# Layer 0's attention follows the neighbour search by three steps instead of four, on one core

### What does this kernel compute?

```python
h = jnp.maximum(_layernorm(x, axis=-1), 0.0)
x = x + gat(h, adj, weight, weight_a1, weight_a2)      # one head
h = jnp.maximum(_layernorm(x, axis=-1), 0.0)
x = x + gat(h, adj, W, a)                              # four heads of 32
return x
# gat: Wh = h @ W; e = leaky_relu(f_src[i] + f_dst[j], 0.2); softmax of e over the
# neighbours of i; out[i] = sum over j of alpha[i, j] * Wh[j]
```

### What does the change do?

LAG and TABLE_LAG fall by one, so pair g-3 is attended in step g; for that the packing of pair g-1 now follows its listing within the same step. The passes of the stream move one step earlier, but for the last, so each still sees as many pairs as before; the passes after the stream see one pair more. Within a step, TensorE turns and projects later among the folds, sends rows of the next pair back ahead of the sum, and sums at the end of the step. The order of ScalarE and VectorE follows.

The constants, the passes, and the steps of ScalarE and TensorE, whole:

```diff
@@ -33,8 +33,8 @@
 L0_BUFS = 3
 EARLY_BUFS = 2
 TAIL_BUFS = 6
-LAG = 4
-TABLE_LAG = 5
+LAG = 3
+TABLE_LAG = 4
 SLOPE = 0.2
 EPS = 1e-5
 BIG = 1e30
@@ -53,10 +53,10 @@
 Pass = namedtuple("Pass", "step first tiles slot slots")
 
 OCT = 2 * QUAD
-STREAM_PASSES = [Pass(16, 0, OCT, 0, 1), Pass(17, OCT, OCT, 0, 1), Pass(19, 2 * OCT, OCT, 0, 1),
-                 Pass(22, 3 * OCT, OCT, 0, 1), Pass(24, 3 * OCT, OCT, 1, 1), Pass(25, 4 * OCT, OCT, 0, 1),
-                 Pass(26, 2 * OCT, OCT, 1, 1), Pass(27, 10 * QUAD, QUAD, 0, 2), Pass(28, OCT, OCT, 1, 1),
-                 Pass(29, 11 * QUAD, QUAD, 0, 2), Pass(30, 4 * OCT, OCT, 1, 1), Pass(31, 12 * QUAD, QUAD, 0, 2)]
+STREAM_PASSES = [Pass(15, 0, OCT, 0, 1), Pass(16, OCT, OCT, 0, 1), Pass(18, 2 * OCT, OCT, 0, 1),
+                 Pass(21, 3 * OCT, OCT, 0, 1), Pass(23, 3 * OCT, OCT, 1, 1), Pass(24, 4 * OCT, OCT, 0, 1),
+                 Pass(25, 2 * OCT, OCT, 1, 1), Pass(26, 10 * QUAD, QUAD, 0, 2), Pass(27, OCT, OCT, 1, 1),
+                 Pass(28, 11 * QUAD, QUAD, 0, 2), Pass(29, 4 * OCT, OCT, 1, 1), Pass(31, 12 * QUAD, QUAD, 0, 2)]
 
 
 class Count:
@@ -796,51 +796,47 @@
                 nc.scalar.activation(std[:, 0:2], mean_var[:, :, 1], ACT.Sqrt, bias=eps_col[:, 0:1])\
                     .then_inc(std_ready, 1)
 
-            def stream_step(g, b, steady, folding=True):
+            def stream_step(g, folding):
 
 
                 a = g - LAG
-                attending = steady or a >= 0
-                if steady or a >= 1:
-                    residual(0, a - 1, (b - 1) % 2)
-                if steady or g >= 2:
-                    distances(g - 2)
-                if steady or a >= 1:
+                if a >= 1:
+                    residual(0, a - 1, (a - 1) % 2)
+                if a >= 0:
+                    exps(0, a)
+                if a >= 1:
                     deviations(a - 1)
-                    relu_pair(a - 1, a - 1, a + 1, not steady and a == 1)
-                if attending:
-                    exps(0, a)
+                    relu_pair(a - 1, a - 1, a + 1, a == 1)
+                if a >= 0:
+                    if a >= 1:
+                        act.wait_ge(sums_ready, a)
+                    weigh(a)
+                if a >= 1:
+                    copy_ht(a - 1, a == 1)
+                note_lists(g - 1)
+                if folding and g > 1:
+                    copy_code(g + 1, (g + 1) % 2, 0, True)
+                if a >= 1:
+                    copy_table(a - 1, a - 1)
+                distances(g - 1)
+                if a >= 0:
+                    weigh_packed(a)
                 if g - 1 in at_step:
                     early_exps(at_step[g - 1])
-                if steady or a >= 1:
-                    copy_ht(a - 1, not steady and a == 1)
-                    copy_table(a - 1, a - 1)
-                if folding and g > 1:
-                    copy_code(g + 1, 1 - b % 2, 0, True)
-                if steady or g >= 2:
-                    store_picks(g - 2)
-                if attending:
-                    if steady or a >= 1:
-                        act.wait_ge(sums_ready, a)
-                    weigh(a)
-                note_lists(g - 1)
-                if attending:
-                    weigh_packed(a)
-                if steady or a >= 1:
+                store_picks(g - 1)
+                if a >= 1:
                     store_table(a - 1)
-                if steady or a + 1 >= 0:
+                if a + 1 >= 0:
                     act.wait_ge(picks_stored, a + 2)
-                    load_picks(a + 1, a + 1, (b + 1) % 2, steady or a + 1 >= 2)
+                    load_picks(a + 1, a + 1, (a + 1) % 2, a + 1 >= 2)
                 if folding:
-                    copy_code(g + 1, 1 - b % 2, 1, True)
+                    copy_code(g + 1, (g + 1) % 2, 1, True)
 
             act.wait_ge(empty_row_stored, 32)
             for g in range(1, NG):
-                stream_step(g, g % 2, False, g + 1 < NG)
-            residual(0, NG - LAG - 1, 1)
+                stream_step(g, g + 1 < NG)
+            residual(0, NG - LAG - 1, (NG - LAG - 1) % 2)
             early_exps(stream - 1)
-            distances(NG - 2)
-            store_picks(NG - 2)
             note_lists(NG - 1)
             distances(NG - 1)
             store_picks(NG - 1)
@@ -1056,41 +1052,37 @@
                     fold(n // (2 * QUARTERS), n % (2 * QUARTERS), n >= 2 * QUARTERS)
             pe.wait_ge(q_tab_ready, NQ)
 
-            def stream_step(g, b, steady, folding=True):
+            def stream_step(g, folding):
                 a = g - LAG
-                if folding and g > 1:
+                first = folding and g > 1
+                if first:
                     fold(g + 1, 0)
-                if steady or a >= 0:
-                    send_back(a, b, 1)
-                if folding and g > 1:
                     fold(g + 1, 1)
-                if steady or g >= 2:
-                    owner_info(g - 2)
-                if folding and g > 1:
                     fold(g + 1, 2)
-                if steady or a >= 1:
-                    turn(a - 1, not steady and a == 1)
-                if folding and g > 1:
+                if a >= 1:
+                    turn(a - 1, a == 1)
+                if first:
                     fold(g + 1, 3)
-                if steady or a >= 1:
-                    project(1, a - 1, not steady and a == 1)
+                if a >= 0:
+                    send_probs(a, a % 2, 1)
+                if a >= 1:
+                    project(1, a - 1, a == 1)
                 if folding:
                     fold(g + 1, 4)
+                spans(g - 1)
+                if folding:
                     fold(g + 1, 5)
-                if steady or a >= 0:
-                    send_probs(a, b, 1)
+                owner_info(g - 1)
                 if folding:
                     fold(g + 1, 6)
-                if steady or a >= 0:
+                    fold(g + 1, 7)
+                if a + 1 >= 0:
+                    send_back(a + 1, (a + 1) % 2, 1)
+                if a >= 0:
                     sum_rows(0, a)
-                if folding:
-                    fold(g + 1, 7)
-                spans(g - 1)
 
             for g in range(1, NG):
-                stream_step(g, g % 2, False, g + 1 < NG)
-            send_back(NG - LAG, (NG - LAG) % 2, 1)
-            owner_info(NG - 2)
+                stream_step(g, g + 1 < NG)
             spans(NG - 1)
             owner_info(NG - 1)
             for a in range(NG - LAG, NG):
```

```diff
@@ -1910,24 +1876,17 @@
 
             def last_lists():
 
-                packs = Packing(NG - 2)
+                packs = Packing(NG - 1)
+                list_pair(Listing(NG - 1, 1))
                 packs.take_spans()
                 packs.take_ends()
                 packs.map_pick()
                 packs.take_info()
-                list_pair(Listing(NG - 1, 1))
-                for m in range(NG - 2, NG):
-                    if m == NG - 1:
-                        packs = Packing(m)
-                        packs.take_spans()
-                        packs.take_ends()
-                        packs.map_pick()
-                        packs.take_info()
-                    packs.ranks()
-                    packs.places()
-                    packs.own_keys()
-                    packs.packed_keys()
-                    packs.packed_indices()
+                packs.ranks()
+                packs.places()
+                packs.own_keys()
+                packs.packed_keys()
+                packs.packed_indices()
 
             def last_attention(a, last_norm):
```

More of the change, by code:

```diff
@@ L1768, in stream_step @@
                 a, p = g - LAG, g % 2
-                listing, packing, attending, norming = g >= 1, g >= 2, a >= 0, a >= 1
-                lists, packs, norm = Listing(g - 1, 1 - p), Packing(g - 2), Norm(a - 1)
+                attending, norming = a >= 0, a >= 1
+                lists, packs, norm = Listing(g - 1, 1 - p), Packing(g - 1), Norm(a - 1)
                 summing = g - 1 in at_step
@@ L1775, in stream_step @@
                     add_direct(a)
-                if listing:
-                    lists.split_first()
+                lists.split_first()
                 first_codes_of(g, p, 0)
-                if packing:
-                    packs.take_spans()
[L1781 to L1784, removed]
+                lists.rest_after(0)
                 first_found(g, p, 0)
@@ L1787, in stream_step @@
                     after = add_packed(0, a)
-                if listing:
-                    lists.split_rest(1)
+                lists.split_rest(1)
+                if attending:
+                    after = leaky(0, a, after)
+                lists.rest_after(1)
+                if attending:
+                    after = mask(0, a, after)
+                drop_first(g, p, 0)
+                lists.split_rest(2)
+                if attending:
+                    after = row_max(0, a, after)
```

(78 more changed lines are left out.)

### Where does the old version spend its time?

One profiled execution on the slowest core, in us unless ns is written; L12 is line 12 of the kernel. 1 busy time (PEld: TensorE's weight loads), 2 busy tenths in 40 slices (PEclk: granted clock), 3 DMA queues, 4 the chain that ended last, 5 costly groups with the idle time before them and its releaser, 6 DMA issues.

```text
span 1154.7 us, 17647 instructions
## 1 busy us (share of the span) xinstructions
PE 849.0 (74%) x4400; PEld 619.5 (54%) x4400; DVE 712.1 (62%) x3443; ACT 594.0 (51%) x1746; POOL 654.2 (57%) x663
## 2 busy tenths in 40 slices
PE   2785797787877787787778778786345278888886
PEld 0452254455455454565455555455345278888786
DVE  7234457656764667657764777766623766666675
ACT  2772356766676667666666656765433122221221
POOL 1000543444345457574557777777776777777773
PEclk9886568888888878878887887876576586666777
DMA  9999999999999999999999999992122233333331
GB/s 297 417 340 368 408 400 402 405 382 399 407 386 399 386 399 401 393 388 372 408 405 389 382 377 386 402 347 46 40 46 60 43 72 71 69 72 72 72 77 45
DMA packets 86432, 324.21 MB, mean 281 GB/s; under 512 B 16862, under 2 KB 41793, under 8 KB 53568
## 3 DMA queue, kind: packets, MB, share of 16 engines
q1 hardware_dynamic: 49328, 277.65, 60.9%
q0 software_dynamic: 20544, 37.49, 12.6%
q10 hardware_dynamic: 16464, 7.98, 2.7%
HBM read 316.02 MB, written 12.85 MB: 285 GB/s over the span
## 4 chain that ended last, share of the span: by engine, by line
PE 24%; DMA 22%; POOL 20%; issue 12%; ACT 11%; DVE 8%; SPq 2%; ACTq 1%; POOLq 0%; DVEq 0%
DMA ring<-adj 21%; PE ps_code L1044 10%; POOL shared L575 8%; POOL ring L575 7%; PE ps_sum L974 3%; PE ps_sum L979 3%; POOL shared L542 2%; ACT shared L728 2%; POOL ring L561 1%; PE ps_sum L970 1%; ACT shared L665 1%; PE ps_h L934 1%; ACT code_sb L691 1%; ACT turned_dist L784 1%; PE ps_sum L976 1%
## 5 line engine op out<-in xcount | busy, mean ns | idle before, releaser
L542 POOL DMA_INDIRECT shared<-table,idx_all x320 | 320.6, 1002 | 374.2 <-DVE idx_all L1730 281.5
L1044 PE MATMUL ps_code<-ring,fold_w 128*128 128x512 fp8e5 x1024 | 346.3, 471 | 104.5 <-DMA ring<-adj 96.2
L1044 PEld LDWEIGHTS ps_code<-ring,fold_w 128*128 128x128 fp8e5 x1024 | 105.3, 115 | 244.1 <-issue 200.4
L561 POOL DMA_INDIRECT early_buf<-table,idx_all x96 | 107.2, 1117 | 34.5 <-issue 27.1
L1675 DVE COPY keys<-ps_h 128x2 f32<-128x2 f32 x32 | 5.1, 160 | 193.1 <-PE ps_h L1003 193.1
L575 POOL DMA_INDIRECT shared<-table,idx_all x100 | 99.7, 997 | 34.5 <-issue 34.5
L575 POOL DMA_INDIRECT ring<-table,idx_all x88 | 85.4, 970 | 26.8 <-issue 26.8
L705 ACT ACTIVATE pick<-shared 128x1024 f32<-128x1024 uint8 x64 | 67.1, 1048 | 62.1 <-PE ps_sum L979 62.1
L979 PE MATMUL ps_sum<-shared,pick 128*128 128x128 f32 x384 | 75.5, 330 | 26.1 <-ACT shared L738 26.1
L713 ACT ACTIVATE score<-score 128x34 f32<-128x34 f32 (+3 forms) x64 | 17.2, 269 | 148.0 <-DVE score L1311 147.7
L954 PEld LDWEIGHTS ps_move<-prob,pick 128*128 128x128 f32 x512 | 80.1, 232 | 24.5 <-DVE prob L1345 18.8
(11 more groups left out here) (224 smaller groups left out, 2003.3 us busy)
## 6 DMA issues: line engine op xcount, KB each, us to landing
ring<-adj SPq DMA_DIRECT2D x256, 1024.0 KB
shared<-table,idx_all POOLq DMA_INDIRECT x420, 2.6
table<-tab ACTq DMA_DIRECT2D x16, 264.0 KB, 15.1
out<-x_sb SPq DMA_DIRECT2D x32, 128.0 KB, 2.0
table<-tab ACTq DMA_DIRECT2D x27, 132.0 KB, 10.0
ring<-table,idx_all POOLq DMA_INDIRECT x124, 2.6
early_buf<-table,idx_all POOLq DMA_INDIRECT x96
table<-tab SPq DMA_DIRECT2D x5, 132.0 KB, 2.1
```

The source lines that it names most:

```text
L542: nc.gpsimd.indirect_dma_start(to, None, tables[0][0:N, :], bass.IndirectOffsetOnAxis(ap=idx_all[:, 2 * m + s, k:k + 1], axis=0), bounds_c ...
L561: nc.gpsimd.indirect_dma_start(early_rows(e)[:, k, t, :], None, tables[1][0:seen * 2 * P, :], bass.IndirectOffsetOnAxis(ap=idx_all[:, p.fi ...
L1044: done = nc.tensor.matmul(ps_code[:, s, :], fold_w[:, fold, :], ring8[:, slot, k, :, 0], start=(fold == 0), stop=(fold == FOLDS - 1))
```

### What were the times without the change?

| | before |
|---|---|
| median of three runs | 1158.11 us (1157.5 to 1161.3) |
| profiled execution's own time | 1156.41 us |
| its span | 1154.7 us |
| granted TensorE clock, mean of the span | 0.77 |
| busy: TensorE, VectorE, ScalarE, GpSimd | 849.0, 712.1, 594.0, 654.2 us |
| moved by DMA | 324.21 MB, mean 281 GB/s |

### What did the forecast say?

It took adjacency loads to bound the stream until about 780 us and GpSimd's gathers to bound what follows. With the stream unchanged and late gathers 16 us earlier, 1158 - 16 = 1142 us, range 1130 to 1158 us.

### Faster or slower?

Run time went up by 4.0%.

| | before | after |
|---|---|---|
| median of four runs | 1157.8 us (1157.07 to 1161.3) | 1204.22 us (1196.44 to 1212.11) |
| ratio to before | | 1.0395, 95% interval 1.0313 to 1.0477 |
| profiled execution's own time, and span | 1156.41, 1154.7 us | 1196.44, 1194.7 us |
| last fold of the stream starts | 782.6 us | 829.0 us |
| first late gather starts | 896.2 us | 933.6 us |

The change made the kernel 4% slower. In the profiled executions the stream of adjacency rows ends 46.4 us later; between it and the late gathers 9.0 us are gained (113.6 to 104.6 us); what follows is 2.6 us longer: 40.0 us together, as the profiled execution of after was the fastest of its four. The medians lie 46.4 us apart; that this is also what the stream lost is chance.

The account below looks back on a forecast made before the run.

Parts of the forecast that it names:

- the longer chain within a step: In each stream step of some 24 us, packing moved behind VectorE's wait of about 6 us was expected to fit.
- the ring of four loads: Adjacency loads in the stream: four in flight were expected to cover TensorE's waits.
- the stream would end where it did: Adjacency stream, bound by its loads until about 780 us: no change in its end expected.
- the right way to lose: In the stream, a step outlasts its loads by 1 us, 28 us over 28 steps: 1170 us; chance of slower 0.12.
- The gain behind the stream: After the stream, late gathers were to start near 880 us instead of 896.2 us, 16 us earlier.
- The count of gathers: GpSimd behind the stream: 32 gathers before the last rows land, 24 left taking 31 us.
- GpSimd has no slack there: Behind the stream, gathers were said to fill GpSimd's time, one starting every 1.30 us.
- the start: GpSimd's chain of gathers behind the stream was to start at about 807 us.

Follow-up runs that it names:

- three edits of order: Changed kernel with TensorE's sum ahead of sending back, VectorE's packing info ahead of a pass's totals, ScalarE's next picks loaded before storing this step's: 1198.86 us.

### Why was the prediction wrong?

The prediction was 1142 us, faster by 16 us; measured were 1204.22 us, slower by 46.4 us (ratio 1.0395, 1.0313 to 1.0477).

**What failed.** It said that the longer chain within a step would fit, that the ring of four loads would cover TensorE's waits, and that the stream would end where it did. It judged the chain by busy shares, under 78 us of 100 for every engine, and by the 6 us that VectorE waited in each step (29.6 us in five waits from 650 to 760 us; 24.4 us in four up to 750 us). Neither tells the length of a chain that goes through all engines and closes on itself. The stream's last fold starts at 829.0 us instead of 782.6. At the 390 GB/s of the kernel before a load of 1 MB takes 2.7 us, so a ring of four covers a single stall of some 11 us, an estimate; it gives nothing back where one step after the other is longer than its loads.

**The main cause of the measured outcome.** The new order closes a chain through a step that no load is part of. From one residual to the next, the 11 steps with a pass (gathers of layer 1, with exponentials and products) took 27.9 us in the mean, where the kernel before took 24.4 us; the 16 others took 23.7 us for 23.1 us. The chain goes: packing of this step, loading of the picks (the matrices that route packed values to their rows), rows of the next pair sent back, sum, residual, norm, turn (a transpose on TensorE), and, behind the turn on TensorE, the fold, probabilities, projection and fold that stand ahead of the next spans. The link that matters is the last: the turn waits for the norm of the pair just summed, and everything behind it on TensorE waits too, though of that only the projection needs the turn. With the turn put behind the last matmuls of the packing and the projection behind the last fold of the step, and ScalarE's copies moved to match, the same work took 1166.65 us (1.0070 of before, 1.0046 to 1.0094): 37.6 of the 46.4 us came back. TensorE's wait for adjacency rows rose from 27.5 back to 104.8 us, its wait for the rows to turn fell from 146.2 to 6.4 us, and the steps took 25.0 us with a pass and 23.6 us without. Turn, projection and copies were moved together, and their shares are not known. The Trainium skill, "TensorE: Matmul & The Clock Gate", section "Step-by-step: what each phase is for", says that only weight loads are pulled ahead and the matmuls stay in program order. The trace agrees: the changed kernel's turn of 731.38 us takes 0.44 us, and the fold behind it starts at 731.82 us, as the turn ends; from 160 to 830 us the turn waited 56.2 us in 26 steps for its rows, up to 2.5 us.

**What of the chain it had seen.** It did name the right way to lose, a step that outlasts its loads with the packing at its end and the sum held back, but priced it at 1 us a step and 28 us in all, with a chance of 0.12; the stream lost 46.4 us. The term was mis-sized most in the steps with a pass, which carried its exponentials and products in the ring: 3.5 us a step, some 39 us over the stream, against 0.6 us a step and 10 us in the others. With the packing's info (whose the packed entries are) taken ahead of the products the kernel took 1190.82 us, so about 13 us were theirs, a size that the spread between executions (9 us there, 16 us in the changed kernel) leaves rough.

**The gain behind the stream.** Expected 16 us, measured 9.0 (113.6 to 104.6 us from the last fold to the late gathers). The count of gathers was right: 32 stand between the first and the last rows of the stretch, 42.4 us (859.33 to 901.77), and the 24 left take the 31 us that they were given. That GpSimd has no slack there holds by their pace of 1.30 us, though the prediction took it from a window of 650 to 750 us, in the stream, where 71 gathers at that pace fill 92 us. What missed is the start. GpSimd of the changed kernel around it:

```profile
854.33 1.00 POOL L561 DMA_INDIRECT early_buf<-table,idx_all  x1 [0.30 <-issue]
859.33 1.00 POOL L561 DMA_INDIRECT ring<-table,idx_all  x1 [4.00 <-DMA table<-tab]
...
900.77 1.00 POOL L542 DMA_INDIRECT shared<-table,idx_all  x1 [0.30 <-issue]
902.08 1.00 POOL L561 DMA_INDIRECT ring<-table,idx_all  x1 [0.31 <-issue]
```

The gather of 859.33 us waits 4 us for a store of the layer 1 table and starts 30.3 us after the last fold, where 24.4 us were assumed. The gathers ahead of it already end 26.3 us after that fold (855.33 us), where the kernel before had them done after 20.6 us. The last step has no loads, and its chain still takes 23.7 us from one loading of the picks to the next (831.30 to 855.02 us).

**The clock.** The granted clock fell from 0.77 to 0.715, and it makes TensorE's part of the ring longer: the four matmuls of a fold take 1.71 us at the lower level, 1.2 GHz (at 708.07 us of the changed kernel), against 0.92 us at 2.4 GHz (at 732.36 us of the kernel before). So it adds to the loss, but can't be the whole of it: two orders of the changed kernel ran at 0.721 to 0.730 and at 0.716 to 0.738 and took 1198.86 and 1166.65 us. How much of the loss would be gone at the clock of before was not isolated: the run meant to lower the clock of the kernel before, by eight more matmuls in a step, raised it to 0.806 and took 1170.13 us. VectorE's work isn't the cause either: it was busy for 751.6 us in the changed kernel and 750.0 us with the turn later.

**What stays open.** With the turn later the stream still ends 15 us after that of before (797.6 us); half of this lies in the steps with a pass and half in the others. In a step with a pass its chain goes through the exponentials and products; taking the norm behind the lists and the info ahead of the products as well gave no more (1168.95 us). Which link sets those steps is not shown. The closed chain was suspected from the start, but each of the five orders tried before the turn was moved missed the time that this theory gave for it. Sending the rows back in the next step, thought to open the ring, closed it through the attention scores, behind which VectorE takes the norm, and took 1236.93 us (1145 to 1165 us forecast); the sum put ahead of the sending back took 1194.87 us (1165 to 1185 us); three edits of order that left the turn where it was took 1198.86 us (1140 to 1168 us). The time with the turn later fell within its forecast, 1150 to 1185 us.

### What carries over to other kernels?

Before a pipeline's lag is shortened, write down the closed chain of a step: from one sum through every engine's fixed order to the next, with the durations of the rows, and compare it with the loads of a step; busy shares and a wait on one engine don't show it. On an engine that runs in order, try an operation that waits for the step before behind those that don't need it; here that gave 37.6 us. And when a link is cut and the time stays or grows, look for the link that all the closed chains share: here five orders took 1191 to 1239 us until the turn was moved. Compare steps of each kind, too: with the sum ahead of the sending back, steps with a pass fell from 27.9 to 25.4 us, but those without rose from 23.7 to 25.3 us, and the stream ended where it had.

### What did the runs show of the hardware?

More work for TensorE raised its granted clock instead of lowering it: eight more matmuls of 128x512 in each of 29 steps of the kernel before took the clock of the run from 0.763 to 0.785 (ten executions) to 0.796 to 0.822 (seven executions). The changed kernel, with the same matmuls as before and 69 us less of waiting for loads, ran at 0.711 to 0.721. Neither how much TensorE does in a step nor how long it waits for loads orders these clocks by itself: by that wait the kernels stand at 27.5 us (the changed kernel), 61.8 us (before, with more matmuls, the highest clock), 96.2 us (before) and 104.8 us (the turn later, 0.716 to 0.738). What does is not shown.
